# Two-decoder-layer kernel: one VectorE maximum over two PSUM banks per key chunk, in place of one per bank

### What is the reference?

```python
def _L1_xattn_ref(query, key, value, Wq, bq, Wk, bk, Wv, bv, Wo, bo, ln_gamma, ln_beta):
    b, sq, _ = query.shape
    residual = query
    q = (query @ Wq + bq).reshape(b, sq, N_HEAD, KEY_DIM)
    k = (key @ Wk + bk).reshape(b, key.shape[1], N_HEAD, KEY_DIM)
    v = (value @ Wv + bv).reshape(b, value.shape[1], N_HEAD, VALUE_DIM)
    scores = jnp.einsum('bqhd,bkhd->bhqk', q, k) / TEMP
    attn = jax.nn.softmax(scores, axis=-1)
    out = jnp.einsum('bhqk,bkhd->bqhd', attn, v).reshape(b, sq, N_HEAD * VALUE_DIM)
    out = out @ Wo + bo + residual
    ...
x = x + jnp.tanh(g_xattn[0]) * _L0_xattn_ref(_layernorm(x), ctx_1024, itok, ...)
x = x + jnp.tanh(g_ffn[0]) * _L0_ffn_ref(_layernorm(x), ...)
x = x + jnp.tanh(g_xattn[1]) * _L1_xattn_ref(_layernorm(x), ctx_1024, ctx_1024, ...)
x = x + jnp.tanh(g_ffn[1]) * _L1_ffn_ref(_layernorm(x), ...)
```

### What does the change do?

A maximum step n is now one chunk c and one head h: PE runs the matmuls of both query halves, into banks 0 and 1, and VectorE takes both maxima in one instruction over 2 x 400 (or 402) elements. There are 8 such pairs instead of 16 single matmuls. Both banks are in use by one pair, so pair n waits for the maximum n - 1. The pairs are placed two places apart from (5, 0) to (9, 2); the single matmuls stood from (5, 0) to (10, 1). The output tile negpart and what follows are the same.

```diff
@@ placement
-         "v0": (9, 1), "v1": (10, 1), "v2": (10, 2), "v3": (11, 1), "rows": (11, 2), "m0": (5, 0),
-         "m1": (5, 2), "m2": (6, 0), "m3": (6, 1), "m4": (6, 2), "m5": (7, 0), "m6": (7, 1),
-         "m7": (7, 2), "m8": (8, 0), "m9": (8, 1), "m10": (8, 2), "m11": (9, 0), "m12": (9, 1),
-         "m13": (9, 2), "m14": (10, 0), "m15": (10, 1), "next": (12, 2)}
+         "m1": (5, 2), "m2": (6, 1), "m3": (7, 0), "m4": (7, 2), "m5": (8, 1), "m6": (9, 0),
+         "m7": (9, 2), "next": (12, 2)}
-DVE_ORDER = ("sums recip q k0 k1 k2 norm k3 m0 m1 m2 pair m3 m4 m5 m6 m7 m8 m9 m10 m11 m12 "
-             "m13 v0 m14 m15 v1 split v2 store v3").split()
+DVE_ORDER = "sums recip q k0 k1 k2 norm k3 m0 m1 pair m2 m3 m4 m5 m6 v0 m7 v1 split v2 store v3".split()
+NM = 2 * NC
@@ PE
-                        c, h, qt = n // (2 * QT), n // QT % 2, n % QT
+                        c, h = n // 2, n % 2
...
-                        if n >= 2 or later(s):
-                            pe.wait_ge(s_mr, 16 * s + n - 1)
+                        if n or later(s):
+                            pe.wait_ge(s_mr, NM * s + n)
                         k0, cols = CHUNK[c]
-                        pe.matmul(PS[:, MAXB[n % 2], 0:cols], QA[:, u, h, qt * P:(qt + 1) * P],
-                                  KA[:, u, h, k0:k0 + cols], start=True, stop=True).then_inc(s_ms, 1)
+                        for qt in range(QT):
+                            last = pe.matmul(PS[:, MAXB[qt], 0:cols], QA[:, u, h, qt * P:(qt + 1) * P],
+                                             KA[:, u, h, k0:k0 + cols], start=True, stop=True)
+                        last.then_inc(s_ms, 1)
@@ VectorE
-                        v.wait_ge(s_ms, 16 * s + n + 1)
-                        cols = CHUNK[n // NC][1]
-                        v.tensor_reduce(negpart[:, n % NC, n // NC:n // NC + 1],
-                                        PS[:, n % 2, 0:cols], AX.X, ALU.max, negate=True)\
-                            .then_inc(s_mr, 1)
+                        v.wait_ge(s_ms, NM * s + n + 1)
+                        c, h = n // 2, n % 2
+                        v.tensor_reduce(negpart[:, QT * h:QT * h + QT, c], PS[:, 0:QT, 0:CHUNK[c][1]],
+                                        AX.X, ALU.max, negate=True).then_inc(s_mr, 1)
```

More of the change, by code:

```diff
@@ L790, in go @@
                                 pe.wait_ge(s_nq, s)
-                        if n in (0, 8):
+                        if n in (0, 4):
                             each = 32 if n else 48
-                            pe.wait_ge(s_dup[u][n // 8], each * (s // 2 + 1) if isinstance(s, int)
+                            pe.wait_ge(s_dup[u][n // 4], each * (s // 2 + 1) if isinstance(s, int)
                                        else each // 2 * (s - u) + each)
-                        if n >= 2 or later(s):
-                            pe.wait_ge(s_mr, 16 * s + n - 1)
+                        if n or later(s):
+                            pe.wait_ge(s_mr, NM * s + n)
                         k0, cols = CHUNK[c]
-                        pe.matmul(PS[:, MAXB[n % 2], 0:cols], QA[:, u, h, qt * P:(qt + 1) * P],
-                                  KA[:, u, h, k0:k0 + cols], start=True, stop=True).then_inc(s_ms, 1)
+                        for qt in range(QT):
+                            last = pe.matmul(PS[:, MAXB[qt], 0:cols], QA[:, u, h, qt * P:(qt + 1) * P],
+                                             KA[:, u, h, k0:k0 + cols], start=True, stop=True)
+                        last.then_inc(s_ms, 1)
                     return go
@@ L876, in step @@
                     work |= {f"v{g}": v(g) for g in range(VG)}
-                    work |= {f"m{n}": m(n) for n in range(NC * 2 * QT)}
+                    work |= {f"m{n}": m(n) for n in range(NM)}
                 def beside(kt, place):
@@ L903, in _ @@
                 v(g)()
-            for n in range(16):
+            for n in range(NM):
                 m(n)()
@@ L1543, in go @@
                             v.wait_ge(s_nm, s)
-                        v.wait_ge(s_ms, 16 * s + n + 1)
-                        cols = CHUNK[n // NC][1]
-                        v.tensor_reduce(negpart[:, n % NC, n // NC:n // NC + 1],
-                                        PS[:, n % 2, 0:cols], AX.X, ALU.max, negate=True)\
-                            .then_inc(s_mr, 1)
+                        v.wait_ge(s_ms, NM * s + n + 1)
+                        c, h = n // 2, n % 2
+                        v.tensor_reduce(negpart[:, QT * h:QT * h + QT, c], PS[:, 0:QT, 0:CHUNK[c][1]],
+                                        AX.X, ALU.max, negate=True).then_inc(s_mr, 1)
                     return go
                 def split():
-                    v.wait_ge(s_mr, 16 * s + 16)
+                    v.wait_ge(s_mr, NM * s + NM)
                     if not (isinstance(s, int) and s == 0):
```

### Where does the old version spend its time?

One profiled execution on the slowest core, in us unless ns is written; L12 is line 12 of the kernel. 1 busy time (PEld: TensorE's weight loads), 2 busy tenths in 40 slices (PEclk: granted clock), 3 DMA queues, 4 the chain that ended last, 5 costly groups with the idle time before them and its releaser, 6 DMA issues.

```text
span 1334.6 us, 25600 instructions
## 1 busy us (share of the span) xinstructions
PE 1139.0 (85%) x7749; PEld 987.4 (74%) x7749; DVE 1020.1 (76%) x2474; ACT 856.5 (64%) x1732; POOL 589.2 (44%) x446
## 2 busy tenths in 40 slices
PE   7787878845699999989999998999999899999986
PEld 3566666723388888878888887888888788888883
DVE  7878878669568788768777876878788678777855
ACT  4344434634267777767777776777777677777762
POOL 0211111025055555545555654555556455555660
PEclk9799989966599999999999999999999999999998
DMA  3000000000111221121112212111221211112200
GB/s 103 1 1 1 1 1 0 1 32 0 41 37 38 53 54 42 31 71 36 37 38 52 57 31 71 36 36 36 51 51 38 71 36 37 37 37 52 51 1 16
DMA packets 30149, 47.26 MB, mean 35 GB/s; under 512 B 5904, under 2 KB 18960, under 8 KB 30096
## 3 DMA queue, kind: packets, MB, share of 16 engines
q1 hardware_dynamic: 30096, 46.65, 14.7%
HBM read 15.14 MB, written 0.52 MB: 12 GB/s over the span
## 4 chain that ended last, share of the span: by engine, by line
PE 40%; DVE 24%; ACT 21%; issue 11%; DMA 2%; DVEq 1%; SPq 1%; ACTq 1%; POOL 0%; POOLq 0%
ACT KA L1096 9%; PE PS L798 7%; PE PS L778 5%; DVE onehot L1197 5%; ACT PH L1124 5%; ACT PR L1125 4%; PE PS L838 4%; PE PS L822 4%; PE PS L823 4%; PE PS L840 4%; PE PS L849 3%; DVE negsplit L1560 3%; DVE T L1259 2%; PE PS L592 2%; ACT P L980 2%
## 5 line engine op out<-in xcount | busy, mean ns | idle before, releaser
L501 POOL TENSOR_TENSOR PL<-PR,PH 123x512 fp32r<-123x512 f32 (+1 forms) x416 | 532.7, 1281 | 435.3 <-ACT PR L1125 345.8
L1124 ACT ACTIVATE PH<-PS 123x512 fp32r<-123x512 f32 (+1 forms) x416 | 248.4, 597 | 159.5 <-PE PS L823 153.2
L1546 DVE TENSOR_REDUCE negpart<-PS 128x1 f32<-128x400 f32 (+1 forms) x512 | 283.7, 572 | 51.9 <-PE PS L798 34.0
L838 PE MATMUL PS<-PH,VH 123*128 123x256 f32 (+1 forms) x832 | 276.5, 343 | 13.9 <-ACT PH L1124 13.9
L1125 ACT ACTIVATE PR<-PS 123x512 f32<-123x512 f32 (+1 forms) x416 | 247.7, 596 | 0.0
L1521 DVE SCALAR_TENSOR_TENSOR KB<-PS,WP,KA 64x400 fp32r<-64x400 f32 (+1 forms) x256 | 162.1, 633 | 98.8 <-ACT KA L1096 97.0
L822 PE MATMUL PS<-QA,KA 128*123 128x256 f32 (+1 forms) x832 | 221.9, 289 | 6.7 <-DVE QB L1567 6.3
L840 PE MATMUL PS<-PH,VL 123*128 123x256 f32 (+1 forms) x832 | 226.1, 282 | 0.0
L823 PE MATMUL PS<-QB,KB 128*123 128x256 f32 (+1 forms) x832 | 215.7, 281 | 0.0
L798 PE MATMUL PS<-KA,QA 128*128 128x400 f32 (+1 forms) x512 | 193.9, 381 | 4.3 <-DVE negpart L1546 2.4
L838 PEld LDWEIGHTS PS<-PH,VH 123*128 123x128 f32 (+1 forms) x832 | 158.2, 190 | 42.5 <-ACT PH L1124 22.2
(11 more groups left out here) (151 smaller groups left out, 1579.3 us busy)
## 6 DMA issues: line engine op xcount, KB each, us to landing
KA<-KA SPq DMA_DIRECT2D x64, 200.5 KB, 2.8
KA<-KA SPq DMA_DIRECT2D x64, 200.0 KB, 3.1
WP<-in_wqkv SPq DMA_DIRECT2D x32, 193.0 KB, 2.8
QB<-QA SPq DMA_DIRECT2D x32, 128.0 KB, 3.1
CT<-in_ctxT SPq DMA_DIRECT2D x4, 801.0 KB, 4.4
WO<-in_wout SPq DMA_DIRECT2D x32, 64.5 KB, 1.8
X<-in_x SPq DMA_DIRECT2D x1, 512.0 KB, 4.5
AT<-in_ctx SPq DMA_DIRECT2D x1, 512.0 KB, 5.1
```

The lines of the kernel that those rows point to most:

```text
L501: pool.tensor_tensor(PL[0:m, c, :], PR[0:m, c, :], PH[0:m, c, :].bitcast(F32), ALU.subtract).then_inc(s_pl, 1)
L838: pe.matmul(o, VH[0:m, u, kt, h, :], p, start=(kt == 0 and h == 0), stop=False, skip_group_check=True)
L1124: a.activation(PH[0:m, c, :], PS[0:m, 2 + c, :], ACT.Exp, scale=SCALE1).then_inc(s_ph, 1)
L1546: v.tensor_reduce(negpart[:, n % NC, n // NC:n // NC + 1], PS[:, n % 2, 0:cols], AX.X, ALU.max, negate=True)\
```

### What were the times without the change?

| | |
|---|---|
| time, median of 3 | 1337.91 us (1335.98 to 1339.26) |
| span of the profiled execution | 1334.6 us |
| PE matmul busy | 1139.0 us, 85% |
| VectorE (DVE) busy | 1020.1 us, 76% |
| ScalarE (ACT) busy | 856.5 us, 64% |
| GpSimd (POOL) busy | 589.2 us, 44% |
| share of the chain that ended last: PE, DVE, ACT | 40%, 24%, 21% |
| granted PE clock, 800 to 860 us / 860 to 920 us | 0.97 / 1.00 of full speed |

### Faster or slower?

The kernel now needs 7.7% more time.

The changed kernel takes 1439.63 us (median, 1438.99 to 1440.4) against 1337.81 us: 1.077 times as long, 95% interval 1.075 to 1.079, 102 us more. The profiled execution spans 1437.2 us.

A forecast was written before the change was run, and what follows sets the result against it. PE was taken to set the pace, its next pair waiting for the joint maximum. On 1337.81 us, 81 us in 31 steps plus 4 us in the first, less some 5 us, gave 1418 us, range 1385 to 1442.

The forecast's parts named there:

- PE bounds the stretch and VectorE's saved time is worth nothing there: Around the chunk maxima PE decides the pace; VectorE's time, 8.0 us a step instead of 9.2, is off the end's path.
- The length of the joint maximum, 1.0 us: On VectorE, one maximum over both banks takes 1.0 us, estimated from 0.58 us for 400 elements and 0.16 for 16.
- The round of 1.7 us: Pair to pair: two matmuls 0.19 + 0.4 us, maximum 1.0, handing over about 0.1, against PE's work of 1.1 to 1.3.
- The loss of a step, 2.6 us: In each loop step, value projections end at 839.1, where old chunk matmuls ended at 836.54: 2.6 us, 81 in 31 steps.
- An earlier split of the maximum, some 5 us back in all: After a step's chunk maxima, the split of the maximum comes earlier and returns some 5 us.
- The first, unoverlapped step, 4 us: In the first step, which nothing overlaps, the change adds 4 us.
- The other side, VectorE's queue as the real pace, 1305 us: Rival: VectorE's queue paces these tiles, PE's rounds hide in waits; 1.2 us a step back, about 1305 us; chance of faster 0.04.

### Why was the prediction right in direction and main mechanism, and short by a fifth?

**The main cause.** The joint maximum starts only when both matmuls of a pair are done and gives both banks back only at its end. The kernel sets two banks aside for these matmuls and the other six for scores, values and projections, so PE cannot run the next pair while VectorE reads. PE, which sets the pace of a step, stands still. In six rounds of a step (the locked rounds) the chunk maxima began 1.72 us apart where PE had 1.1 to 1.3 us of work (six or eight matmuls 0.12 us apart and the pair, twice 0.19 us), and each step grew from 28.86 to 31.96 us. Two maxima in place of the joint one, with each bank handed over by itself in both directions, took the kernel from 1439.6 to 1376.6 us. With the banks still handed over together, two instructions gave 1450.1 us: it is the hand-over, not the form of the instruction. How much of it is the release to PE and how much the signal to VectorE is not shown. Shortening the joint maximum to half its columns shortened the round by just what the maximum lost (1.72 to 1.31 us) and gave 1365.5 us, so the length of time for which PE is kept out counts.

**PE bounds the stretch and VectorE's saved time is worth nothing there: right.** VectorE became 21.5 us less busy over the whole kernel, but stood 0.72 us in every locked round and 121.2 us in all waiting for the chunk matmuls, and the kernel became 102 us slower.

**The length of the joint maximum, 1.0 us: right.** It took 0.993 us on average. The saving was put at 1.2 us a step. By the records it is 512 x 0.572 us before minus 256 x 0.993 us, or 39 us of record time, 1.2 us a step; but records that follow closely overlap, and busy time of this group went only from 283.7 to 254.2 us.

**The round of 1.7 us (two matmuls, the maximum and the handing over): right.** It was 1.72 us, step after step, and the first maximum began behind the low key part as said. Counted from the first maximum, the seventh pair of matmuls was forecast 9.6 us later and came 9.64 us later (921.22 - 911.58). The second pair followed 1.05 us later, at 912.63, where PE had stood 0.74 us.

**The loss of a step, 2.6 us: too small, it was 3.1 us.** This is the mis-sized term: it gave 95 us in the 31 steps of the loop instead of 81, 14 of the missing 22 us. The rounds were right; what stands behind them was not. The forecast set the end of the value projections 3.9 us behind the start of the seventh pair, and it was 4.2 us (921.22 to 925.38). It then compared this end with that of the last chunk matmul before, 836.54, instead of that of the same value projections, 836.34. These are the two errors, 0.3 and 0.2 us. The last of these projections ahead of the split, on PE, in the changed kernel and before:

```profile
921.22 0.63 PE L798 MATMUL PS<-KA,QA 128*128 128x400 f32 x2
...
924.34 1.04 PE L777 MATMUL PS<-WP,CT 128*123 128x128 f32 x8
```

```profile
835.30 1.04 PE L778 MATMUL PS<-WP,CT 128*123 128x128 f32 x8
...
836.10 0.43 PE L798 MATMUL PS<-KA,QA 128*128 128x400 f32 x1
```

**An earlier split of the maximum, some 5 us back in all: it never came.** The split still stands behind the low part of the second value group on VectorE, and began 1.3 us after the end of that group's matmuls, as before (926.65 against 925.38; before 837.65 against 836.34). That the last maximum was finished earlier returned nothing. With 1 us in the first step this makes 20 of the missing 22 us.

**The first, unoverlapped step, 4 us: right within 1 us.** It was 4.9 us. It ran from the first maximum at 358.86 to negmax at 373.99 us, before from 356.01 to 366.22 us. Here eight rounds instead of sixteen maxima stand alone, and halfway the granted clock of PE fell to 0.50 of full speed, the lower level of 1.2 GHz, after PE had been busy 5.15 of 9 us; the round rose from 1.72 to 2.12 us. Five such rounds, each 0.4 us longer, make 2 of the 15.1 us. Before, the clock was low in this place too, 0.63 on average. This is the view by stretches (us; busy us and instructions of PE, weight loads, VectorE, ScalarE, GpSimd; clock, DMA share, GB/s), first of the changed kernel, then of the kernel before:

```profile
355.00:364.00 9.00, 5.15 (x26) 3.71 (x24) 5.17 (x7) 3.23 (x5) 0.00 (x0) 0.88 0.05 14
364.00:374.00 10.00, 4.50 (x10) 2.00 (x8) 4.97 (x6) 0.00 (x0) 0.00 (x0) 0.50 0.00 0
```

```profile
356.00:366.00 10.00, 7.62 (x14) 3.61 (x14) 8.28 (x17) 0.65 (x1) 0.00 (x0) 0.63 0.00 0
```

In the steps of the loop the clock stayed at 0.97 to 1.00 in every 100 us from 500 us on (before 0.98 to 1.00), so it has no part in the 3.1 us a step.

**The other side, VectorE's queue as the real pace, 1305 us: refuted.** With two maxima and each bank handed over by itself, VectorE had more to do than in the changed kernel (1012.4 us busy against 998.6), and the kernel was 63 us faster. The sum was off as well: 1.2 us in 31 steps off 1338 us is 1301 us.

**What the prediction did not name** is a second, separable part: the place of the pairs. It used the fact that the first maximum waits behind the low key part, but took all of the loss as a consequence of the joint release. With each bank handed over by itself 42.6 us over before were still left. The first pair takes both banks while VectorE is not ready for it; before, the second single matmul could go on into the free bank. Moving the pairs two places later took this kernel to 1353.0 us, 16.5 us over before. Of these, 12.5 us appear as a longer wait of PE for ScalarE's exponential (26.4 us, before 13.9), at the place where a chunk matmul ran before. That this is the reason was argued from the waits and not tested, and the last 4 us stay open.

The Trainium skill, Perfetto Trace Analysis, section Optimizing Scalar/DVE Operations, says: "If Scalar/Vector aren't saturated, but are causing bubbles on other engines, breaking up instructions may allow work to be completed sooner." The runs agree, with a condition: broken up and still released together the kernel was slower (1450.1 us), broken up and handed over part by part it was 63 us faster. The Trainium skill, Perfetto Trace Analysis, section Optimization Strategy, reads a gap that repeats on the engine that should be saturated as a possible lack of SBUF or PSUM for the next tile. The repeated wait of PE here, 94.5 us at the weight loads, is such a gap; no run gave the pairs a third or fourth bank.

### What carries over to other kernels?

These are the lessons of this one kernel. Before joining two instructions of a consumer into one, ask when their buffers come free: the longer instruction holds all of them to its end, and with no spare buffer the producer's round becomes its own time plus the consumer's plus two hand-overs. Compare that round (here 0.6 + 1.0 + 0.1 us) with the producer's own work from one round to the next (1.1 to 1.3 us, its part of the round included), and count the difference once for every round. Then see what the moved work used to fill: a matmul that filled a wait may have cost nothing there, as was argued here and not tested. The busy time that the join saves counts only on the engine that sets the pace, and two instructions back to back may cost hardly more than one (here 1.06 us against 0.99), so measure their distance from start to start rather than adding their records.

### What did the runs show of the hardware?

- A maximum of VectorE over 2 x 200 elements in two PSUM banks took 0.576 us (median), one over 400 elements in one bank 0.575 us, and one over 2 x 400 took 0.993 us: reading across banks cost nothing that can be seen, and an element cost about 1.04 ns ((0.993 - 0.576) / 400).
- Two maxima of 400 elements that followed each other directly took 1.06 us together, 0.07 us more than the joint one, both without a signal between them and where each had a wait and a signal of its own. In the kernel before, twelve maxima in a row stood 0.59 us apart (7.11 us for the twelve from 383.38); why that is more is not shown. The fixed cost that the join could save was much smaller than twice the record suggests.
- From the end of a joint maximum to the start of the next stood 0.72 to 0.74 us in every locked round at full clock, whatever the maximum's length (0.58, 0.99 or, as two, 1.06 us).
